# A decoder kernel on one core: causal attention's softmax division moved behind its mixing product, and half of the linear attention laid between graph attention's heads

## The chip, the cores and the metric

One core of a Trainium2 chip runs the whole program. The metric is the device time of one execution in microseconds, lower is better. The engines are TensorE (PE in the profile; PEld is its weight load), VectorE (DVE), ScalarE (ACT), GpSimd (POOL) and SyncE (SP, which issues the loads). Each runs its own instructions in order and waits on semaphores for the others.

## The reference, cut to what matters

Two post-norm decoder layers on x of 4 sequences x 256 tokens x 256 channels:

```python
x = layernorm(x + linear_attention(x))        # 16 heads of 16, features elu+1, divided by the sum of the keys
x = layernorm(x + graph_attention(ctx, x))    # 8 heads, two layers
x = layernorm(x + ternary_swiglu(x))          # weights rounded to -1, 0, 1 times their mean
x = layernorm(x + causal_attention(x))        # 16 heads of 16
x = layernorm(x + latent_attention(x, ctx))
x = layernorm(x + mixture_of_experts(x))      # top 2 of 8
# causal_attention, for each sequence and head:
scores = where(causal, -inf, q @ k.T / sqrt(16))
out = softmax(scores, axis=-1) @ v            # then @ Wo.T
```

## The kernel before

All tokens live in SBUF as 8 tiles of 128 (a *pair* p is 4 tiles, 512 tokens). The program is written engine by engine: every engine has a function for each stage, and loops of numbered steps k lay the pieces of several heads over one another. Nothing reorders them; the order is the written one, and semaphores (`a_` linear attention, `b_` graph attention, `c_` SwiGLU, `d_` causal attention, `fo_` the folding of weights) tie the engines together. The eight PSUM banks are handed on by `claim(bank, freed_by)`, which makes TensorE wait until the bank's last reader is through.

**Linear attention** is `project_in`, then `linear_attention(p)` and `linear_out(p)`: key-value products (L413), numerators and denominators (L422), VectorE's masks (L1309) and division (L1321 to L1324), transposes, ScalarE's copy `at0`, and the output product (L368). Pair 0 stands ahead of the first graph features. Pair 1 stands behind `edge_sums(0)` and ahead of `stage_b`.

**Graph attention** is `stage_b`, 64 head-halves at one a step. In step k TensorE forms `edge_sums(k + 2)` (L483, L484), turns the probabilities of k - 3 (L349), and every fourth step mixes (L505). ScalarE does the leaky ReLU (L974) and the exponentials (L986); VectorE the mask with the row minimum (L1359), the reciprocal (L1350) and the move of the turned block (L1368); GpSimd divides the probabilities (L1777). Three further jobs are laid into the steps by tables. `FOLDS` puts products of later weights on TensorE ("g", "b", "c": L583, L594, L606). `TERNARY_STEPS` rounds SwiGLU's weights on VectorE (L1413), from a comparison that GpSimd has made (L1767, L1786, `below`). `FEATURE_STEPS` makes the next features. The folds' weights are loaded over the raw SwiGLU weights, once all nine ternary pieces are done (semaphore `quant`).

**Causal attention** is `stage_d`: 32 steps of two heads (8 steps a sequence), and a tail. In step k TensorE forms `scores(k + 1)` (L672), turns the probabilities of k - 2 (6 transposes, L349), and every second step `mix(j)` multiplies four heads by the values (L695), into bank 5. VectorE masks the scores and finds the row minimum (L1536), takes the reciprocal of the row sums (L1550), moves every other turned head (L1556), and every fourth step moves bank 5 into `atd` (L1562). ScalarE takes the exponentials with their row sums (`accum_out`, L1107) and moves the other turned heads. GpSimd multiplies the probabilities by the reciprocals (`divide`, L1804), and only then may they be turned (`d_norm`). Between these lies the preparation of the next sequence: query-key products (L627), rotary rotation on VectorE (`rotate`), rounding on ScalarE (`rounded`), the rounding's rest on VectorE (`rest`, L1513), transposes, and moves by ScalarE. `out_pieces(b)` (L379) makes sequence b's output. Steps 0, 8, 16 and 24 begin a sequence.

Of the kernel before, what the change touches and what calls it, by code (L numbers as in the profile page):

```python
# [35 lines left out]
P = 128  # L36
# [22 lines left out]
RESIDUAL_STEPS = {2 * DP: (0, 0), 3 * DP: (0, 1), 3 * DP + 6: (1, 0)}  # L59
# [6 lines left out]
FOLDS = {22: (0, "g", 0, 6), 23: (0, "g", 1, 7), 30: (0, "b", 0, 4), 31: (0, "b", 1, 4), 32: (0, "b", 2, 4),  # L66
# [3 lines left out]
TERNARY_STEPS = {4: (0, 0), 6: (0, 1), 7: (0, 2), 9: (1, 0), 10: (1, 1), 12: (1, 2), 13: (2, 0), 14: (2, 1), 15: (2, 2)}  # L70
# [10 lines left out]
def build_decoder(nc, x, x_t, ctx_rows, ctx_t, wa, gat_w0, gat_w1, gat_a, gat_b, ffn1, ffn3, ffn2,  # L81
# [3 lines left out]
    with ctx:  # L85
# [105 lines left out]
        fmin, a_tok, at0 = carve(A1, 8256, 3, 512), carve(A1, 9792, 2, D), carve(A1, 10816, 2, PT)  # L191
# [7 lines left out]
        nmin_d, sum_d = sb("nmin_d", [P, 6, 2]), sb("sum_d", [P, 6, 2])  # L199
# [44 lines left out]
        sum_ps, sums_done, abs_done, below_done, quant = (sem("c_" + n) for n in "sum_ps sums abs below quant".split())  # L244
# [93 lines left out]
        def _(pe):  # L338
# [65 lines left out]
            def linear_attention(p):  # L404
# [12 lines left out]
                for tt in range(TPP):  # L417
                    ps = claim(tt, (a_tok_done, TPP * p + tt + 1))
                    if tt % 2 == 0:
                        pe.wait_ge(kvm_done, 2 * p + tt // 2 + 1)  # L420
# [1533 lines left out]
```

## Time and profile before

| | us |
|---|---|
| median of 3 runs (703.20 to 708.74) | 704.27 |
| the profiled execution | 706.91 |
| its span, first to last instruction | 704.9 |
| TensorE busy in the span | 613.6 (87%) |
| VectorE busy | 499.3 (71%) |
| ScalarE busy | 395.6 (56%) |
| GpSimd busy | 281.0 (40%) |

The span is 2.0 us shorter than the profiled execution's time, and that execution lies 2.6 us above the median. Positions below are microseconds from the span's start. Graph attention's steps take the span from 63 to 208, causal attention's from 282 to 403.5. A busy TensorE is one with a matmul in flight, not one at its peak.

### The profile page before, as it was taken

The numbers are of one execution on the slowest core, as the hardware profiler recorded it, in microseconds if no ns is written. First come the engines' busy times: TensorE is split into PE (matmuls) and PEld (weight loads), VectorE is DVE, ScalarE is ACT, GpSimd is POOL, SyncE is SP. The second block draws the span as 40 slices with busy tenths as digits, with TensorE's granted clock in tenths as the row PEclk, the third lists the DMA queues.
The fourth block names the chain that finished last, engine by engine and source line by source line (L and its number), as shares of the span: only waits on it lengthen the run. The fifth ranks groups of instructions, "written<-read, shape, count | busy, mean of one in ns | idle before, by whom it ended". The sixth has DMA issues, their size and how long they took to land.

```text
span 704.9 us, 13376 instructions
## 1 busy us (share of the span) xinstructions
PE 613.6 (87%) x4374; PEld 489.1 (69%) x4374; DVE 499.3 (71%) x1532; ACT 395.6 (56%) x1176; POOL 281.0 (40%) x450
## 2 busy tenths in 40 slices
PE   6968669999876978787978879999999999999992
PEld 2546547888764864556656658888787788888882
DVE  1675998898978555878878468787888576445446
ACT  1522677887953336789797446655466474333230
POOL 0025786565652000446495273444455321222001
PEclk9978898999989999999998959999999999999997
DMA  8600015030003004000000000000001111000001
GB/s 236 232 1 0 2 27 182 18 106 1 1 1 150 1 0 175 6 2 1 1 1 2 1 1 1 1 2 2 1 1 47 46 46 46 1 1 1 1 0 60
DMA packets 7545, 24.82 MB, mean 35 GB/s; under 512 B 2125, under 2 KB 3085, under 8 KB 6861
## 3 DMA queue, kind: packets, MB, share of 16 engines
q1 hardware_dynamic: 7477, 23.97, 10.5%
q8 instruction: 36, 0.59, 0.3%
q14 instruction: 32, 0.26, 0.1%
HBM read 22.92 MB, written 1.05 MB: 34 GB/s over the span
## 4 chain that ended last, share of the span: by engine, by line
PE 61%; DVE 19%; ACT 9%; issue 7%; POOL 2%; DMA 1%; DVEq 0%; POOLq 0%; SPq 0%; ACTq 0%
PE bank L869 12%; PE bank L349 9%; PE bank L882 6%; PE bank L802 4%; PE bank L759 4%; PE bank L778 3%; PE bank L818 3%; DVE A L1359 3%; ACT A L1107 2%; PE bank L557 2%; ACT A L986 2%; DVE stat L1254 2%; PE bank L400 2%; DVE A L1368 2%; PE bank L570 2%
## 5 line engine op out<-in xcount | busy, mean ns | idle before, releaser
L349 PE MATMUL bank<-ident,A 128*128 128x128 f32 x864 | 127.7, 287 | 33.9 <-POOL A L1777 13.0
L349 PEld LDWEIGHTS bank<-ident,A 128*128 128x128 f32 x864 | 100.7, 147 | 53.3 <-issue 20.9
L1777 POOL TENSOR_SCALAR A<-A 128x256 f32<-128x256 f32 x128 | 83.4, 662 | 49.7 <-DVE A L1350 48.3
L1129 ACT ACTIVATE A<-bank,A 128x256 f32<-128x256 f32 x128 | 58.9, 472 | 55.6 <-DVE A L1587 55.6
L1804 POOL TENSOR_SCALAR A<-A 128x256 f32<-128x256 f32 x128 | 59.2, 479 | 66.1 <-DVE A L1581 65.5
L1804 POOL TENSOR_SCALAR A<-A,sum_d 128x128 f32<-128x128 f32 (+1 forms) x128 | 57.6, 468 | 62.5 <-DVE sum_d L1550 62.4
L869 PE MATMUL bank<-RF 128*128 128x512 f32 x288 | 67.7, 390 | 0.0
L1754 POOL TENSOR_SCALAR veps<-mean_var 128x4 f32<-128x4 f32 x12 | 3.7, 310 | 160.3 <-DVE mean_var L1257 160.1
L986 ACT ACTIVATE A<-A 128x256 f32<-128x256 f32 x128 | 63.5, 500 | 0.0
L869 PEld LDWEIGHTS bank<-RF 128*128 128x128 f32 x288 | 53.3, 188 | 10.6
L1107 ACT ACTIVATE A<-A,nmin_d 128x128 f32<-128x128 f32 (+1 forms) x128 | 56.6, 453 | 5.3 <-DVE nmin_d L1536 5.2
L1669 DVE TENSOR_TENSOR A<-A,bank 128x512 f32<-128x512 f32 x32 | 21.9, 688 | 52.9 <-ACT A L1175 28.0
L974 ACT ACTIVATE A<-bank 128x512 f32<-128x512 f32 x64 | 37.8, 592 | 37.2 <-PE bank L484 30.3
L1175 ACT ACTIVATE A<-bank 128x512 f32<-128x512 f32 x32 | 19.0, 598 | 69.8 <-PE bank L869 69.8
L1359 DVE CUSTOM_DVE_ANT_0 A<-A 128x256 f32<-128x256 f32 x128 | 50.7, 432 | 4.5 <-ACT A L974 4.3
L1536 DVE CUSTOM_DVE_ANT_0 A<-bank,tri 128x128 f32<-128x128 f32 (+1 forms) x128 | 38.4, 351 | 16.7 <-PE bank L672 10.0
L1587 DVE TENSOR_REDUCE A<-bank 128x2 f32<-128x512 f32 x64 | 42.7, 674 | 5.8 <-PE bank L778 5.7
L920 ACT ACTIVATE A<-bank 128x128 f32<-128x128 f32 (+3 forms) x42 | 16.4, 428 | 51.8 <-PE bank L400 20.6
L1594 DVE COPY A<-bank 128x512 f32<-128x512 f32 x64 | 41.2, 682 | 5.1 <-PE bank L349 5.1
L1368 DVE COPY A<-bank 128x512 f32<-128x512 f32 x64 | 43.7, 684 | 0.3 <-PE bank L349 0.2
L483 PE MATMUL bank<-R,RA 104*128 104x256 f32 x128 | 41.2, 342 | 2.4 <-issue 1.5
L1812 POOL TENSOR_TENSOR RF<-MW,RF 128x1536 fp32r<-128x1536 f32 (+1 forms) x8 | 21.4, 2670 | 52.4 <-ACT RF L920 52.4
(183 smaller groups left out, 1522.5 us busy)
## 6 DMA issues: line engine op xcount, KB each, us to landing
MW<-moe_dram SPq DMA_DIRECT2D x8, 768.0 KB, 4.4
MW<-ffn_dram SPq DMA_DIRECT2D x3, 768.0 KB, 17.8
MW<-m_q_dram SPq DMA_DIRECT2D x2, 1024.0 KB, 7.7
MW<-m_o_dram SPq DMA_DIRECT2D x1, 2048.0 KB, 8.1
MW<-m_kcq_dram SPq DMA_DIRECT2D x2, 768.0 KB, 7.4
XT<-x_t_dram SPq DMA_DIRECT2D x2, 512.0 KB, 5.5
X<-x_dram SPq DMA_DIRECT2D x1, 1024.0 KB, 15.0
out_dram<-X SPq DMA_DIRECT2D x2, 512.0 KB, 2.6
```

Of the source, the lines that this page charges most:

```text
L349: return pe.transpose(dst, src, ident[:])
L483: pe.matmul(to, sel_r[:, h, :], rows[:, j * S:(j + 1) * S], start=True, stop=False)
L869: last = pe.matmul(ps[:], w_[:, part, c, mc * P:(mc + 1) * P], x_[:, c, :], start=(i == 0), stop=(i == 5))
L882: last = pe.matmul(ps[:, (tt % 2) * D:(tt % 2 + 1) * D], g_[:, (2 * u + mc) % 4, tt * P:(tt + 1) * P], w_[:, 2, mc, :], start=(i == 0), st ...
L986: last = act.activation(pb[:, n % 4, s * S:(s + 1) * S], eb[:, n % 2, s * S:(s + 1) * S], ACT.Exp, bias=nmax_b[:, n % 4, s:s + 1], scale=-1.0,
L1107: last = act.activation(pd[:, n % 6, o:o + w], ns_d[:, n % 3, o:o + w], ACT.Exp, bias=nmin_d[:, n % 6, s:s + 1], scale=-1.0, accum_out=sum ...
L1129: last = act.activation(pe_[:, n % 6, s * S:(s + 1) * S], bank[n % 3][:, s * S:(s + 1) * S], ACT.Exp, bias=nmax_e[:, n % 6, s:s + 1], accu ...
L1359: last = dve.tensor_tensor_reduce(eb[:, n % 2, s * S:(s + 1) * S], nl[:, n % 2, s * S:(s + 1) * S], mask[lp % 2][:, 2 * j + s, :], 1.0, BI ...
L1368: dve.tensor_copy(ptb[n // 4 % 2][:, n % 4, :], bank[2 + n % 2][:]).then_inc(b_ev, 1)
L1587: dve.tensor_reduce(nmax_e[:, n % 6, :], bank[n % 3][:].rearrange("p (s n) -> p s n", s=2), AX.X, ALU.max, negate=True).then_inc(e_max, 1)
L1777: last = pool.tensor_scalar(w, w, sum_b[:, n % 4, s:s + 1], 1.0, ALU.mult, ALU.mult)
L1804: last = pool.tensor_scalar(w, w, sums[:, n % ring, s:s + 1], 1.0, ALU.mult, ALU.mult)
```

## The change

- **Causal attention.** Exponentials no longer give row sums. They are turned undivided as soon as they are there (`d_exp`). `mix(j)` gets eight more matmuls, with a block of ones (`one_d`) in place of the values, so that bank 5 holds the mixed heads in its first 256 columns and each row's sum, spread over the head's 16 rows, in the next 256. Every fourth step ScalarE copies all 512 columns to `mix_d`, and VectorE divides (`divide_mixed`: a reciprocal of 128 columns, a product) in two halves in the two steps that follow.
- VectorE's reciprocals of the row sums and GpSimd's divisions are gone. VectorE's `rest` and `context_rope` move to GpSimd. `out_pieces(2)` moves from step 29 to 33, and the residual that reads it from 30 to 34. The set-up of `vp` on GpSimd waits for the normalized x of the second block instead of its output.
- **Graph attention.** Pair 1's linear attention moves into steps 0 to 8 (`second_half` on TensorE). The ternary pieces move from steps 4 to 15 to steps 12 to 28, and make their own comparison on VectorE. The folds move behind them.

```diff
-RESIDUAL_STEPS = {2 * DP: (0, 0), 3 * DP: (0, 1), 3 * DP + 6: (1, 0)}
+RESIDUAL_STEPS = {2 * DP: (0, 0), 3 * DP: (0, 1), 4 * DP + 2: (1, 0)}
-FOLDS = {22: (0, "g", 0, 6), 23: (0, "g", 1, 7), 30: (0, "b", 0, 4), 31: (0, "b", 1, 4), 32: (0, "b", 2, 4),
-         33: (0, "b", 3, 4), 35: (0, "c", 0, 5), 36: (0, "c", 1, 5), 38: (0, "c", 2, 6), 39: (0, "c", 3, 6),
+FOLDS = {33: (0, "g", 0, 4), 34: (0, "g", 1, 5), 36: (0, "b", 0, 5), 37: (0, "b", 1, 5), 38: (0, "b", 2, 5),
+         39: (0, "b", 3, 5), 40: (0, "c", 0, 6), 41: (0, "c", 1, 6), 43: (0, "c", 2, 4), 44: (0, "c", 3, 4),
...
+TERNARY_STEPS = {12 + 2 * n: (n // 3, n % 3) for n in range(9)}
...
+            def second_half(k):
+
+                if k == 0:
+                    key_values(1)
+                elif k < 3:
+                    numerators(1, 2 * k - 2)
+                    numerators(1, 2 * k - 1)
+                elif k < 5:
+                    turn_tokens(1, 2 * k - 6)
+                    turn_tokens(1, 2 * k - 5)
+                elif k < 9:
+                    attention_out(1, k - 5)
...
-                        pe.wait_ge(d_norm, n + 1)
+                        pe.wait_ge(d_exp, n + 1)
...
-                        claim(5, (d_fin, j // 2 + 1))
+                        claim(5, (d_mixed, j // 2 + 1))
...
+                    for kt in range(2):
+                        for n in range(4 * j, 4 * j + 4):
+                            q = 32 * (n % 4)
+                            last = pe.matmul(bank[5][q:q + 32, S + kt * P:2 * S], one_d[:, e, :],
+                                             ptd[:, n % 8, kt * S:kt * P + S], start=False,
...
+                    if k == 4:
+                        linear_out(1)
...
+                    if k >= 8 and k % 4 == 0:
+                        g = (k - 8) // 4
+                        act.wait_ge(d_av, 2 * g + 2)
+                        if g >= 2:
+                            act.wait_ge(d_fin, 2 * g - 2)
+                        copy(mix_d[:, g % 2, :, :], bank[5][:].rearrange("p (a n) -> p a n", a=2)).then_inc(d_mixed, 1)
...
-                                                      bias=nmin_d[:, n % 6, s:s + 1], scale=-1.0,
-                                                      accum_out=sum_d[:, n % 6, s:s + 1])
+                                                      bias=nmin_d[:, n % 6, s:s + 1], scale=-1.0)
...
+                    if k == 0:
+                        mask_values(1)
+                    if 1 <= k < 5:
+                        divide_tokens(1, k - 1)
-                    if k == 2:
+                    if k == 9:
                         norm_stats(0, 1)
-                    if k == 5:
+                    if k == 12:
                         norm_scale(0, 1)
...
+                under = below[k // 4 % 2][:, k % 4 * n:(k % 4 + 1) * n]
+                link(dve.tensor_scalar(under, raw[i][:, a:b], neg_half[:, i:i + 1], 1.0, ALU.is_lt, ALU.mult))
...
+                dve.reciprocal(mix_d[:, g % 2, 1, t], mix_d[:, g % 2, 1, t]).then_inc(d_rec, 1)
+                dve.wait_ge(d_rec, n + 1)
+                dve.tensor_tensor(atd[:, g % 4, t], mix_d[:, g % 2, 0, t], mix_d[:, g % 2, 1, t], ALU.mult).then_inc(d_fin, 1)
...
-            pool.wait_ge(y_ready, 2 * TILES)
-            pool.memset(vp, 0.0).then_inc(d_zero, 1)
+            pool.wait_ge(x_ready, 2 * TILES)
+            pool.memset(one_d[:], 0.0)
+            link(pool.memset(vp, 0.0))
...
-            divide(0, 5 * AH // 2, d_rec, d_norm, pd, sum_d, 6, ((0, P), (P, 3 * P)), per=2)
...
+            for T in range(4):
+                rest(T)
+            context_rope()
```

The order in which the instructions stand, at three places. First TensorE at the head of `stage_b`: the rows behind the second `edge_sums`. Before, these are edge sums, step after step (L483, L484):

```order
L368 MATMUL bank7<-WA,A1 128x256 x3
L483 MATMUL bank1<-R1,RA 128x256 [waits a_tok]
L484 MATMUL bank1<-RA,R1 128x256
L483 MATMUL bank1<-R1,RA 128x256
L484 MATMUL bank1<-RA,R1 128x256
L483 MATMUL bank0<-R1,RA 128x256 [waits a_tok]
```

After, where edge sums are L497 and L498, pair 1's key-value products (L405) and its numerators (L414) stand between them:

```order
L498 MATMUL bank0<-RA,R1 128x256
L405 MATMUL bank6<-A0 128x136 [waits a_v,a_feat,b_trow]
L405 MATMUL bank6<-A0 128x136 x3
L405 MATMUL bank7<-A0 128x136 [waits a_v,a_feat,b_ft]
L405 MATMUL bank7<-A0 128x136 x3
L497 MATMUL bank1<-R1,RA 128x256 [waits b_lr]
L498 MATMUL bank1<-RA,R1 128x256
L497 MATMUL bank1<-R1,RA 128x256
L498 MATMUL bank1<-RA,R1 128x256
L414 MATMUL bank4<-A0 128x136 [waits a_kvm,a_at]
```

The whole chain of pair 1 that stood ahead of the first of these edge sums now waits inside the steps. Second, TensorE at the end of step 5 of `stage_d`. Before, two heads are turned (L349, waiting for the division, `d_norm`), in other steps followed by a mix, and then the next scores:

```order
L349 MATMUL bank3<-ident,A1 128x128 [waits d_evd,d_norm]
L349 MATMUL bank3<-ident,A1 128x128 x2
L349 MATMUL bank4<-ident,A1 128x128 [waits d_eva,d_norm]
L349 MATMUL bank4<-ident,A1 128x128 x2
L672 MATMUL bank1<-RD 128x256 [waits d_max,d_qkt,d_v]
```

After, in step 5, the turns (L353) wait for the exponentials, and the mix (L711) is followed by the sums (L717):

```order
L353 MATMUL bank3<-ident,A1 128x128 [waits d_evd,d_exp]
L353 MATMUL bank3<-ident,A1 128x128 x2
L353 MATMUL bank4<-ident,A1 128x128 [waits d_eva,d_exp]
L353 MATMUL bank4<-ident,A1 128x128 x2
L711 MATMUL bank5<-E1,A1 32x256 [waits d_eva,d_evd,fo_es]
L711 MATMUL bank5<-E1,A1 32x256 x3
L711 MATMUL bank5<-E1,A1 32x128 x4
L717 MATMUL bank5<-E1,one_d 32x256 x4
L717 MATMUL bank5<-E1,one_d 32x128 x4
L688 MATMUL bank2<-RD 128x256 [waits d_max]
```

Each mix is twice as many matmuls, ahead of the next scores. Third, VectorE in step 9, from the move of a turned head through the rotation of the next tile (L1495 to L1505) to the first mask of step 10. Before:

```order
L1550 RECIPROCAL sum_d<-sum_d 128x4 [waits d_exp]
L1556 COPY E1<-bank3 128x384 [waits d_av,d_pt]
L1495 TENSOR_TENSOR A1<-bank6,rope 128x512 [waits d_rope,d_qk_ps]
L1497 TENSOR_TENSOR A1<-bank6,rope 128x32x8 x2
L1505 TENSOR_TENSOR A1<-A1 128x512 [waits d_lo,d_hi,d_t1]
L1536 ISA A1,nmin_d<-bank2,tri 128x128 [waits d_exp,d_s]
```

After, with the rotation at L1520 to L1530 and the mask at L1559:

```order
L1575 COPY E1<-bank3 128x384 [waits d_av,d_pt]
L1538 RECIPROCAL mix_d<-mix_d 128x128 [waits d_mixed]
L1540 TENSOR_TENSOR E1<-mix_d 128x128 [waits d_rec]
L1520 TENSOR_TENSOR A1<-bank6,rope 128x512 [waits d_rope,d_qk_ps]
L1522 TENSOR_TENSOR A1<-bank6,rope 128x32x8 x2
L1530 TENSOR_TENSOR A1<-A1 128x512 [waits d_lo,d_hi,d_t1]
L1559 ISA A1,nmin_d<-bank2,tri 128x128 [waits d_exp,d_s]
```

The small reciprocal is gone, and a half of the division stands ahead of the rotation and of the next mask.

## Rows read from the trace of the kernel before

**Rows 1.** Busy time by engine in stretches of both stages (TensorE's clock after POOL).

```profile
core 0: us, PE busy (x) PEld busy (x) DVE busy (x) ACT busy (x) POOL busy (x), PEclk, DMA share, GB/s
...
51.20:139.03 87.83, 71.18 (x487) 56.35 (x488) 72.62 (x265) 56.88 (x178) 59.57 (x69) 0.88 0.16 46
68.30:108.90 40.60, 28.13 (x182) 20.30 (x183) 39.56 (x139) 28.11 (x90) 30.92 (x39) 0.85 0.11 27
139.03:183.16 44.13, 43.67 (x397) 36.44 (x396) 37.44 (x143) 37.96 (x119) 27.89 (x42) 1.00 0.14 43
283.50:311.20 27.70, 21.99 (x156) 15.60 (x156) 20.14 (x94) 24.64 (x89) 13.27 (x31) 0.94 0.00 1
311.20:340.90 29.70, 25.32 (x206) 18.66 (x202) 24.52 (x104) 24.41 (x90) 15.47 (x33) 0.94 0.01 2
340.90:366.60 25.70, 22.30 (x200) 16.44 (x196) 20.64 (x91) 23.75 (x89) 19.83 (x37) 1.00 0.01 2
366.60:381.10 14.50, 11.46 (x88) 8.30 (x88) 12.38 (x61) 11.38 (x41) 9.85 (x22) 0.76 0.00 1
381.10:403.50 22.40, 19.15 (x182) 15.26 (x178) 13.05 (x49) 12.27 (x46) 7.72 (x19) 1.00 0.01 2
```

**Rows 2.** VectorE in order of time, 51 to 69 us.

```profile
54.43 0.51 DVE L1309 TENSOR_TENSOR A<-bank,block_mask 128x136 f32<-128x136 f32 x2 [3.22 <-PE bank L413]
...
68.33 0.43 DVE L1359 CUSTOM_DVE_ANT_0 A<-A 128x256 f32<-128x256 f32 x1 [4.35 <-ACT A L974]
```

**Rows 3.** VectorE's groups by line and shape (busy us, mean ns).

```profile
L1550 DVE RECIPROCAL sum_d<-sum_d 128x4 f32<-128x4 f32 x32 | 5.5, 172 | 0.8
...
L1413 DVE SCALAR_TENSOR_TENSOR ternary<-MW,half_scale,WCa 128x512 fp32r<-128x512 f32 x6 | 4.4, 737 | 0.0
...
L1322 DVE RECIPROCAL A<-A 128x16 f32<-128x16 f32 x8 | 2.0, 253 | 0.3
L1333 DVE TENSOR_SCALAR A<-X 128x1024 f32<-128x1024 f32 x2 | 1.4, 680 | 0.1
```

**Rows 4.** TensorE in order of time, graph attention's steps with folds.

```profile
117.04 1.57 PE L583 MATMUL bank<-MW 64*96 64x64 f32 x16
...
144.62 1.00 PE L606 MATMUL bank<-A,MW 128*128 128x64 f32 x8
145.45 0.61 PE L349 MATMUL bank<-ident,A 128*128 128x128 f32 x4
146.38 1.00 PE L606 MATMUL bank<-A,MW 128*128 128x64 f32 x8
...
147.90 1.07 PE L505 MATMUL bank<-A 128*32 128x256 f32 x16
```

**Rows 5.** VectorE in order of time, the same four normalizations twice.

```profile
224.07 3.69 DVE L1271 TENSOR_SCALAR X<-R,mean_var,rstd 128x256 f32<-128x256 f32 x4 [0.31 <-POOL rstd L1755]
...
254.49 1.38 DVE L1271 TENSOR_SCALAR X<-R,mean_var,rstd 128x256 f32<-128x256 f32 x4
```

**Rows 6.** GpSimd's groups by line and shape.

```profile
L1786 POOL TENSOR_SCALAR WCa<-MW,neg_half 128x512 f32<-128x512 f32 x3 | 7.3, 2433 | 0.0
...
L1824 POOL TENSOR_TENSOR WCr<-WCa,RF 128x512 fp32r<-128x512 f32 x4 | 5.1, 1279 | 0.3
```

**Rows 7.** TensorE in order of time, steps 7 and 8 of causal attention.

```profile
309.67 0.82 PE L349 MATMUL bank<-ident,A 128*128 128x128 f32 x6
310.42 0.86 PE L695 MATMUL bank<-E,A 128*32 128x256 f32 x16
311.21 0.50 PE L672 MATMUL bank<-RD 64*128 64x256 f32 x4
311.64 1.99 PE L627 MATMUL bank<-WA,XT 128*128 128x512 f32 x4
```

**Rows 8.** VectorE in order of time: the first rest, and the last move.

```profile
272.93 1.29 DVE L1513 TENSOR_TENSOR A<-A 128x512 f32<-128x512 f32 x2 [0.54 <-ACT A L920]
...
401.06 0.42 DVE L1562 COPY E<-bank 128x256 f32<-128x256 f32 x1 [1.32 <-PE bank L695]
```

**Rows 9.** ScalarE's copy of 512 PSUM columns (group by line).

```profile
L974 ACT ACTIVATE A<-bank 128x512 f32<-128x512 f32 x64 | 37.8, 592 | 37.2 <-PE bank L484 30.3 <-DVE A L1359 6.8
```

More of the change, by code:

```diff
@@ L415, in linear_attention @@
                     last.then_inc(kva_ps, 1)
[L417 to L420, printed above, removed]
-                    for c in range(2):
-                        last = pe.matmul(ps[:, c * NV:(c + 1) * NV], qf[p][:, c, tt * P:(tt + 1) * P],
-                                         kvm[:, tt // 2, c, :], start=True, stop=True)
-                    last.then_inc(nd_ps, 1)
@@ L1522, in stage_d @@
                 norm_scale(2, 1)
-                for T in range(2):
-                    rest(T)
-                for k in range(DP * B + 5):
+                for k in range(DP * B + 7):
                     b, i = k // DP, k % DP
@@ L1698, in _ @@
             stage_a(1)
-            linear_attention(0)
+            mask_values(0)
+            for tt in range(TPP):
+                divide_tokens(0, tt)
             dve.wait_ge(consts_ready, 1)
@@ L1763, in _ @@
             inverse_std(0, 0)
-            pool.wait_ge(sums_done, 1)
-            for i, w in enumerate(raw[0:2]):
-                pool.tensor_scalar(below[i % 2][:, 0:w.shape[1]], w, neg_half[:, i:i + 1], 1.0, ALU.is_lt, ALU.mult)\
-                    .then_inc(below_done, 1)
             for k in range(GN + 3):
@@ L1791, in _, with divide @@
             inverse_std(1, 1)
-            pool.wait_ge(y_ready, 2 * TILES)
-            pool.memset(vp, 0.0).then_inc(d_zero, 1)
+            pool.wait_ge(x_ready, 2 * TILES)
+            pool.memset(one_d[:], 0.0)
+            link(pool.memset(vp, 0.0))
+            for e in range(2):
+                last = pool.memset(one_d[:, e, e * AD:(e + 1) * AD], 1.0)
+            last.then_inc(d_zero, 1)
             inverse_std(2, 0)
             inverse_std(2, 1)
-            def divide(first, end, reciprocals, divided, probs, sums, ring, spans, per=1):
+            def divide(first, end, reciprocals, divided, probs, sums, ring, spans):
                 for n in range(first, end):
-                    pool.wait_ge(reciprocals, n // per + 1)
+                    pool.wait_ge(reciprocals, n + 1)
                     for s, (a, b) in enumerate(spans):
@@ new lines, in split_folded @@
+            def split_folded():
+                pool.wait_ge(fo_cs, 4)
+                pool.wait_ge(d_hi, TILES)
+                pool.wait_ge(d_lo, TILES)
+                for q in range(4):
+                    c, w = q // 2, slice(q % 2 * 512, (q % 2 + 1) * 512)
+                    link(pool.tensor_copy(wc_hi[:, c, w], WC[:, c, w]))
+                    last = pool.tensor_tensor(wc_lo[:, c, w], WC[:, c, w], wc_hi[:, c, w].bitcast(F32), ALU.subtract)
+                last.then_inc(wc_split, 1)
```

226 lines of the change are left out of this document (110 added, 116 removed), and 4 rows, old and new, of the table FOLDS.

## The prediction

> **What bounds the kernel now.** I read busy times by stretch first [rows 1]. The stretches are cut at the start of VectorE's reciprocal in graph attention's steps 33 (139.03) and 54 (183.16), and of the scores that open causal attention's steps 0, 8, 16, 24 and 28 (283.5 to 381.1); 403.5 is the end of its last output product. The reader is to see which engine has no gap left. From 68.3 to 108.9 us, graph attention's first steps, that is VectorE (39.56 of 40.60 us busy). From 139.0 to 183.2, where the folds lie, it is TensorE (43.67 of 44.13, clock 1.00). Causal attention has no such engine: in steps 16 to 23 (340.9 to 366.6) ScalarE is busy for 23.75 of 25.70 us and TensorE for 22.30. So I looked at single waits next. VectorE's largest gaps before graph attention gets going come from pair 1's linear attention: 3.22 us for the key-value products, 4.35 us for the second edge sums, which stand behind pair 1's output product [rows 2]. Last I took the length of each kind of piece, as the distance between one start and the next.
>
> **Linear attention into the turns.** From 51.2 to 139.0 VectorE is busy for 72.62 of 87.83 us [rows 1], so 15.2 us are idle. Its work for pair 1 stays; what can go is the idle time. Two gaps I expect to remain: the masks must wait for the key-value products (about 2.4 us, bounded by the 3.22 of [rows 2]), and ScalarE, which runs in order, holds back exponentials in step 4 while it waits for the turned tokens (about 2 us, bounded by nothing and the 4.35 us gap). That leaves 4.5 us idle of 15.2: 10.7 us off. VectorE gains the nine comparisons. Their cost is not in the trace. The nearest rows are 0.34 us (half of a 1024-column tensor_scalar, 0.680) and 0.74 us (the ternary step itself, 512 columns) [rows 3]; with a link wait of some 0.1 and now and then a wait for GpSimd, which divides probabilities meanwhile, I take 0.65, nearer the upper row: 9 x 0.65 = 5.9 us (bounds 3 and 8). Two things come back: the normalization of pair 0 and three masks ran beside GpSimd's long comparisons and took longer than elsewhere; I put 2 us on that, bounded by 0 and the 2.3 us by which a blocked group of four normalizations stretched (3.69 against 1.38 [rows 5]). Sum to step 33: -10.7 + 5.9 - 2.0 = **-6.8 us** (bounds -12 and 0).
>
> The folds give part of that back. Before, two "g" products (1.5 us each, [rows 4]) and three "b" products (0.84 each: 144.62 to 145.45, for the same 16-row form) stood ahead of step 33; now they stand in steps 33 to 53, where TensorE had 0.46 us free [rows 1]. 2 x 1.5 + 3 x 0.84 = 5.5 us. By pieces, those 21 steps hold 21 x 1.18 (turn and edge sums 0.93, from 145.45 to 146.38; a quarter of a mix of 1.0 [rows 4]) + 16.1 of folds + 5.2 of features = 46.1 us, and the old ones 40.6, which took 44.1. If the old 3.5 us of gaps are filled, 46.1 is the end, +2; if they stay, +5.5. Middle: **+3.9 us**. Stage together: **-2.9** (-10 to +5).
>
> **Second block's set-up.** GpSimd's memset of `vp` ran while VectorE normalized pair 1: 3.69 us for what elsewhere takes 1.38 [rows 5]. Now the memset starts behind those four. TensorE was itself 0.6 us short of waiting for it: **-0.6 us** (-2.3 to 0).
>
> **Causal attention.** The doubled mix costs what the mix costs, 0.79 us (310.42 to 311.21 [rows 7]): same row count, same columns. There are 16, so +12.6 us on TensorE; nothing else leaves TensorE. What leaves are GpSimd's division and the row-sum reads of ScalarE, so the question is how much idle time of TensorE goes.
> - Start: the first `rest` took VectorE 1.29 us [rows 8] and stood right ahead of TensorE's first transposes. On GpSimd 512 columns take 1.28 (subtraction), at worst 2.43 (comparison) [rows 6]; twice that is 2.6 or 4.9. **+1.3** (0 to +3.6).
> - Steps 0 to 7 (27.7 us): two more mixes, 1.6 us, against a ScalarE that was busy for 24.64 of these and now has less. **-0.5** (-2 to +1.6).
> - Steps 8 to 15 and 16 to 23 now hold the same work. The second took 25.7 at clock 1.00 with TensorE busy for 22.3 [rows 1]. Four more mixes make 25.5 busy, or 28.9 if no gap closes. VectorE decides: steps 8 and 9 rotate tiles, steps 9 and 10 now divide. A reciprocal of 128 columns I work out from two rows: 4 columns 172 ns, 16 columns 253 ns [rows 3], so 6.75 ns a column and 1.01 us; with its wait and the product (0.25) 1.35 us a half. That stands ahead of the rotation and so ahead of step 10's mask, for which the next scores wait: about 1.4 us of TensorE in each eight steps. I take 28 for both: **-1.7 and +2.3** (-4.2 to 0; -0.2 to +3.2).
> - Steps 24 to 27 (14.5 us, clock 0.76): VectorE's chain of residual, statistics, normalization sets them; it gains two divisions, and TensorE two mixes, against a shorter wait at the start. **0** (-4 to +2).
> - Steps 28 to the end: four more mixes, 3.2 us, against gaps of 22.4 - 19.15 = 3.3 [rows 1], some of which came from the output product that moves: **+2** (0 to +3.2).
> - Behind the last mix stood a copy of 0.42 us [rows 8]; now stand a ScalarE copy of 0.59 [rows 9] and two halves of 1.35, with nothing to hide them, since the output product needs both: **+2.9** (+2.3 to +3.6).
>
> GpSimd's `rest`, `context_rope` and weight splits I cost at nothing later: its 128 divisions are gone, and each `rest` has a step or more before TensorE turns that tile. Without this cover a tile costs up to 3.6 us.
>
> Sum: +1.3 - 0.5 - 1.7 + 2.3 + 0 + 2 + 2.9 = **+6.3 us**.
>
> **All together** -2.9 - 0.6 + 6.3 = +2.8. The profiled execution (706.91, 2.0 of it outside the span) becomes 709.7; it stood 2.6 above the median, so against the median of 704.27 I say **707.1 us**.
>
> The ternary comparison meets a rule that speaks against it. In these steps GpSimd divides probabilities nearly all the time (30.92 of 40.60 us busy [rows 1]), and a GpSimd memset did stretch VectorE's normalizations [rows 5]. The Trainium skill says (SBUF — State Buffer, section "Who interferes with whom") that a VectorE tensor_scalar in a two-port mode and a GpSimd operation share a port pair, that whoever starts first keeps it for the whole instruction and the other blocks fully. The rows agree for a memset; no row shows it for these two kinds. By that rule the comparison itself would wait, and the sum would be the last rival's.
>
> **Rivals.**
> 1. *TensorE's gaps were ScalarE's and GpSimd's doing, and close.* For it: ScalarE's 23.75 of 25.70. Causal attention then takes the low side: +1.3 - 1.5 - 4 + 0 - 2 + 1 + 2.9 = -2.3. The fold steps fill likewise, +2, so the stage gives -4.8. With -0.6: 704.3 - 7.7 = **696.6**. Decided where steps 16 to 23 take under 26 us.
> 2. *Slower: VectorE's reciprocal halves take the place of GpSimd's division as what TensorE waits for.* Each half stands in front of a rotation or a mask, no gap of TensorE closes, and the sums are paid in full: 12.6 + 1.3 + 2.9 = 16.8, less the 3.5 us by which steps 8 to 15 lose VectorE's `context_rope`: +13.3. With -2.9 and -0.6: **714.1**. It decides from the point where steps 8 to 10 hold more VectorE than TensorE work.
> 3. *The linear attention isn't hidden.* TensorE runs in order; if turns wait behind each `a_tok`, the 10.7 us shrink to 7: **711**.
> 4. *Comparisons block on GpSimd.* Each waits for up to a division pair and holds one back: 9 x 0.6 more, **712.5**.
>
> **How the numbers follow.** About 1% (7 us) is what a measurement of this kernel can tell from no change. Forecast 0.40, rival 1 0.25, rival 2 0.19, rival 3 0.10, rival 4 0.06. Rival 1 lies over 1% below the median, rivals 2 and 4 over 1% above, the forecast and rival 3 within. So faster 0.25, same 0.50, slower 0.25. The range, 696 to 715, reaches past rival 1 by a little and past rival 2, and leaves the far ends of both.
>
> **What would show it.** Step 33's reciprocal near 132 us, step 54's near 180; TensorE without a gap between. Causal attention's two middle sequences of eight steps near 28 us each, with TensorE waiting for VectorE's minimum in their third step. A gap of some 3 us on TensorE ahead of the last output product. GpSimd nearly idle. I am wrong if the sums take less than a mix, if steps 16 to 23 stay at 25.7, or if step 33 comes no sooner.

## The result, and the profile after

The changed kernel takes 709.96 us (median, 709.63 to 711.58) where the kernel before took 703.74 beside it: a ratio of 1.0079, with a 95% interval of 1.0050 to 1.0109. Its profiled execution took 709.63 us (span 707.8).

The two traces, cut at the same events (the reciprocals and scores that [rows 1] are cut at; the last cut is the first scores of latent attention):

| stretch | before | after | difference | predicted |
|---|---|---|---|---|
| start to step 33's reciprocal | 139.0 | 129.5 | -9.5 | -6.8 |
| to step 54's | 44.1 | 47.0 | +2.9 | +3.9 |
| to step 65's | 24.6 | 26.4 | +1.8 | 0 |
| to causal attention's step 0 | 75.7 | 75.9 | +0.2 | +0.7 |
| its steps 0 to 7 | 27.7 | 24.9 | -2.8 | -0.5 |
| steps 8 to 15 | 29.7 | 29.2 | -0.4 | -1.7 |
| steps 16 to 23 | 25.8 | 27.5 | +1.7 | +2.3 |
| steps 24 to 27 | 14.5 | 15.6 | +1.1 | 0 |
| step 28 to latent attention | 22.3 | 30.7 | +8.3 | +4.9 |
| the rest | 301.4 | 301.1 | -0.3 | 0 |
| span | 704.9 | 707.8 | +2.9 | +2.8 |

One stretch of one and the same kernel can differ by up to 1.6 us between executions (e1 below), so single small differences in this table say little.

The stretches of the changed kernel, as in [rows 1] (a second number behind an engine is its count of instructions; TensorE's clock stands after POOL); the last row is causal attention as a whole:

```profile
core 0: us, PE busy (x) PEld busy (x) DVE busy (x) ACT busy (x) POOL busy (x), PEclk, DMA share, GB/s
50.40:129.51 79.11, 64.99 (x441) 50.15 (x442) 73.06 (x273) 56.64 (x177) 41.56 (x64) 0.89 0.07 17
129.51:176.49 46.98, 46.58 (x432) 39.76 (x430) 37.88 (x143) 38.59 (x120) 27.89 (x42) 1.00 0.31 99
278.76:303.71 24.95, 21.45 (x189) 15.35 (x190) 18.27 (x85) 20.82 (x55) 10.59 (x12) 1.00 0.01 2
303.71:332.93 29.22, 26.43 (x268) 19.12 (x265) 22.50 (x91) 22.18 (x58) 5.32 (x4) 1.00 0.01 2
332.93:360.44 27.51, 24.71 (x264) 18.36 (x261) 20.95 (x88) 22.17 (x58) 12.74 (x12) 1.00 0.01 2
360.44:376.01 15.57, 11.85 (x124) 8.23 (x120) 13.15 (x55) 8.93 (x23) 1.26 (x2) 0.89 0.01 2
376.01:406.66 30.65, 23.03 (x244) 18.22 (x241) 18.18 (x54) 14.22 (x36) 0.00 (x0) 0.94 0.00 1
278.76:406.66 127.90, 107.46 (x1072) 79.27 (x1073) 93.06 (x370) 88.32 (x230) 29.91 (x30) 0.97 0.01 2
```

Up to step 33 VectorE is now idle for 6.0 of 79.1 us, before for 15.2 of 87.8. GpSimd, busy for 66 us of causal attention before, is busy for 29.9 there, and ScalarE for 88.3 instead of 96.5. Yet the stage is 7.9 us longer. What TensorE waited for in it says why. The kernel before, TensorE's waits from 283.5 to 403.6 us (total, times, longest):

```profile
PE bank L672 <- DVE nmin_d L1536: 10.4, 9, 2.6
PE bank L349 <- DVE E L1556: 2.6, 4, 0.8
PE bank L349 <- ACT RD L920: 1.6, 2, 0.9
...
```

and the changed kernel, from 278.8 to 406.9:

```profile
PE bank L688 <- DVE nmin_d L1559: 8.7, 8, 2.0
PE bank L353 <- ACT RD L945: 3.3, 5, 0.8
PE bank L372 <- DVE E L1540: 3.2, 1, 3.2
PE bank L781 <- DVE RF L1494: 1.7, 1, 1.7
PE bank L353 <- ACT E L945: 1.5, 2, 1.3
PE bank L781 <- DVE RD L1506: 1.4, 1, 1.4
...
```

All groups together are 20.0 us before and 21.2 after, and in neither list stands GpSimd. Its division, which the change takes away, was nothing that TensorE waited for, and in this stage of the trace before no other engine waited for GpSimd either. The sums, 16 of 0.65 to 0.76 us each (from their start to that of what stands behind them), did not make the waits shorter. TensorE's busy time grows by 7.2 us and not by these some 12: the mix itself is through in 0.67 us instead of 0.79, which takes off some 2 us, and the rest goes with the clock, 0.97 in this stage and 0.94 before.

Two of the new waits are easy to read. In step 9, VectorE's half of the division stands ahead of the rotation, and that ahead of step 10's row minimum (L1559), for which the next scores wait. The changed kernel, all engines in order of time:

```profile
306.96 0.94 DVE L1538 RECIPROCAL mix_d<-mix_d 128x128 f32<-128x128 f32 x1
...
307.94 0.29 DVE L1540 TENSOR_TENSOR E<-mix_d 128x128 f32<-128x128 f32 x1
...
308.15 0.68 DVE L1520 TENSOR_TENSOR A<-bank,rope 128x512 f32<-128x512 f32 x1
...
310.14 0.28 DVE L1559 CUSTOM_DVE_ANT_0 A<-bank,tri 128x128 f32<-128x128 f32 x1
...
310.92 0.50 PE L688 MATMUL bank<-RD 64*128 64x256 f32 x4 [1.44 <-DVE nmin_d L1559]
```

That is 1.44 us, and 1.45 in the next sequence. Behind step 28 it is ScalarE's copy of the mix. ScalarE and TensorE in order of time:

```profile
371.17 1.21 PE L353 MATMUL bank<-ident,X 128*128 128x128 f32 x8 [0.66 <-DVE KVT L1501]
...
374.95 1.13 PE L717 MATMUL bank<-E,one_d 128*32 128x256 f32 x16
...
376.16 0.60 ACT L945 ACTIVATE mix_d<-bank 128x512 f32<-128x512 f32 x1 [4.77 <-PE bank L717]
...
376.65 1.08 ACT L945 ACTIVATE RF<-bank 128x512 fp32r<-128x512 f32 x2
377.61 0.51 ACT L945 ACTIVATE E<-bank 128x384 f32<-128x384 f32 x1
378.26 0.52 PE L353 MATMUL bank<-ident,A 128*128 128x128 f32 x3 [1.26 <-ACT E L945]
...
380.88 0.36 PE L781 MATMUL bank<-RF,WCr 128*128 128x256 f32 x1 [1.67 <-DVE RF L1494]
```

ScalarE waits 4.77 us for the sums of the group. Behind that copy on its queue stand two moves of turned tokens (RF), which latent attention's queries need and whose transposes (L353, ident,X) were through at 372.4, and the move of a turned head (E). TensorE then waits 1.26 us for the head and 1.67 us for what VectorE makes of those tokens. No run moved the copy, so that it is the copy that holds them back is read from this trace and not tested.

### The profile page after: what moved, and what is told of

It reads as the page before. It is cut to its first block, busy times and chain, and to the rows that moved or that the text cites. A ratio compares the mean times of both kernels' runs of the same rounds, so it can differ in the third digit from the quotient of the medians.

```text
span 707.8 us, 13646 instructions
## 1 busy us (share of the span) xinstructions
PE 619.3 (87%) x4630; PEld 492.9 (70%) x4630; DVE 497.6 (70%) x1509; ACT 388.5 (55%) x1056; POOL 231.4 (33%) x344
## 4 chain that ended last, share of the span: by engine, by line
PE 67%; DVE 18%; ACT 6%; issue 6%; POOL 2%; DMA 1%; DVEq 0%; POOLq 0%; SPq 0%; ACTq 0%
PE bank L891 12%; PE bank L353 11%; PE bank L904 6%; PE bank L824 4%; PE bank L781 4%; PE bank L800 3%; PE bank L572 3%; PE bank L840 3%; DVE A L1391 2%; DVE A L1400 2%; PE bank L393 2%; PE bank L642 2%; DVE stat L1285 2%; PE bank L519 2%; PE bank L585 1%
## 5 line engine op out<-in xcount | busy, mean ns | idle before, releaser
L353 PE MATMUL bank<-ident,A 128*128 128x128 f32 x864 | 127.5, 286 | 34.2 <-POOL A L1783 12.9
L353 PEld LDWEIGHTS bank<-ident,A 128*128 128x128 f32 x864 | 100.8, 147 | 53.8 <-POOL A L1783 19.4
L1559 DVE CUSTOM_DVE_ANT_0 A<-bank,tri 128x128 f32<-128x128 f32 (+1 forms) x128 | 38.9, 353 | 29.8 <-PE bank L688 19.9
L1140 ACT ACTIVATE A<-A,nmin_d 128x128 f32<-128x128 f32 (+1 forms) x128 | 48.3, 472 | 6.4 <-DVE nmin_d L1559 6.3
L497 PE MATMUL bank<-R,RA 104*128 104x256 f32 x128 | 41.7, 345 | 1.5 <-issue 1.5
L1825 POOL TENSOR_TENSOR A<-A 128x512 f32<-128x512 f32 x16 | 20.7, 1315 | 57.6 <-ACT A L945 57.6
```

What stands on the lines that cost most here:

```text
L353: return pe.transpose(dst, src, ident[:])
L497: pe.matmul(to, sel_r[:, h, :], rows[:, j * S:(j + 1) * S], start=True, stop=False)
L1140: last = act.activation(pd[:, n % 6, o:o + w], ns_d[:, n % 3, o:o + w], ACT.Exp, bias=nmin_d[:, n % 6, s:s + 1], scale=-1.0)
```

## The experiments

**e1, the kernel before once more.**

> The kernel before, unchanged, to see which stretch holds the 2.6 us by which its profiled execution (706.91) lay above its median. If that execution was slow in graph attention, step 33's reciprocal comes near 136.5 us here instead of 139.0, and of the 4.9 us that graph attention seems to gain only 2.3 are real. If it was slow after causal attention, the stages up to 403.5 us stay where they were and the end comes 2.6 us sooner. If the excess lies outside all stages (spread), no stretch of eight steps differs by over 0.5 us.

It took 704.71 us. Step 33 stands at 139.01, as in the first trace, so graph attention was not slow there. The difference sits in single stretches, and each time with the clock. Its windows for steps 8 to 15 and for the stretch ahead of causal attention:

```profile
310.88:339.12 28.24, 23.86 (x204) 17.28 (x201) 24.50 (x104) 24.04 (x90) 15.48 (x33) 1.00 0.01 2
209.07:283.21 74.14, 60.97 (x369) 45.84 (x367) 46.60 (x106) 31.38 (x56) 7.85 (x10) 0.98 0.20 79
```

The same steps took 29.70 us at clock 0.94 in [rows 1], with 25.32 of TensorE work instead of 23.86; the second stretch took 75.7 us at 0.95. The stretch to step 65 went the other way (25.9 us at 0.80 against 24.6 at 0.86). So one execution differs from another of the same kernel by 1.3 to 1.6 us in a stretch. None of the expected readings holds as written.

**e2, the graph attention part alone; e3, the causal attention part alone.** e2 has the first of these two changes of the diff ahead, e3 the second (each with all that belongs to its part):

```diff
+            def second_half(k):
+                if k == 0:
+                    key_values(1)
...
-                        pe.wait_ge(d_norm, n + 1)
+                        pe.wait_ge(d_exp, n + 1)
```

> Only the graph attention part (linear attention of pair 1 in the turns, ternary pieces with their own comparison, folds moved); causal attention as before. Theory: this part gains by itself what the traces show up to step 65, 4.9 us, less at most the 2.6 us that the profiled execution of before was slow: 699 to 702 us, ratio 0.993 to 0.997. Rival: the gain is eaten before causal attention by what follows (folds late, TensorE full), 703 to 705, ratio 1.00.

> Only the causal attention part; graph attention as before. Theory: it costs what the traces show between the end of graph attention and the end of causal attention, 7.9 + 0.2 us: 711 to 713 us, ratio 1.010 to 1.013; of this 8.3 us fall behind step 28. Rival: the earlier start of causal attention in the changed kernel is what makes its tail late (the tail waits for something with a fixed time, such as a load or the folded weights), then alone it costs 4 us or less, 706 to 708.

e2: 699.17 us, ratio 0.9925 (0.9896 to 0.9953). e3: 715.79 us, ratio 1.0159 (1.0125 to 1.0192). The two parts add up: -0.75% and +1.59% make +0.84%, and the whole change has +0.79%. e2 lies at the edge of what its theory said, e3 above it: causal attention alone costs 11.2 us by the medians, not 8.1. Its trace has 130.2 us for the stage where the changed kernel's has 127.9, with TensorE's clock at 0.94 against 1.00 in steps 0 to 7 and at 0.90 against 0.94 behind step 28. The rival is out: e3's tail is no artefact of an earlier start, from step 28 to latent attention it takes 31.9 us.

**e4, the last product's first pieces wait for the first halves alone.**

```diff
-                    pe.wait_ge(d_fin, 4 * (b + 1))
                     for piece in pieces:
+                        pe.wait_ge(d_fin, 4 * b + 3 + piece // 2)
```

> The changed kernel, but the output product's pieces for the first 128 tokens of a sequence wait only for the first halves of the divisions. Theory: the wait of 3.22 us ahead of the last output product shrinks by the second half (0.94 + 0.29, with its hand-over 1.2 us), and the product runs at full clock again (1.9 instead of 3.47 us): 2.0 to 2.7 us off, 707.3 to 708, ratio to before 1.004 to 1.006. Rival 1: the low clock stays, as TensorE still waits 2 us: 1.2 us off, 708.8. Rival 2: the start of latent attention hangs on GpSimd's normalization and weight splits, and nothing comes off: 710, ratio 1.008.

708.87 us, 1.0066 (1.0039 to 1.0092). The wait shrank from 3.22 to 2.03 us, but the product still took 2.85 us at a clock of 0.78, and the scores behind it began at a clock of 0.50. That is rival 1 by the trace; the interval overlaps with the changed kernel's, so the times alone don't tell.

**e9, the wait ahead of the last product filled.**

```diff
+                for _ in range(24):
+                    transpose(bank[3][:, 0:P], ident[:])
                 out_pieces(B - 1, range(4))
```

> The changed kernel with 24 transposes of the identity into a free bank (24 x 0.125 = 3.0 us at full clock) in TensorE's 3.22 us wait ahead of the last output product; they add nothing to the result. Theory: that product takes 3.47 us instead of 1.9 because TensorE's clock fell while it waited, so with the wait filled it takes 1.9 and latent attention's first scores come 1.5 us sooner: ratio to before 1.005 to 1.007. Rival: the product is slow for another reason (its operands are written at that moment), it stays at 3.4 us, and the time stays at 1.008.

708.35 us, 1.0051 (1.0028 to 1.0074), in number as the theory has it, though this interval too overlaps with the changed kernel's. TensorE at the end of the changed kernel, and then of e9:

```profile
403.26 3.47 PE L372 MATMUL bank<-WA,E 128*128 128x256 f32 x8 [3.22 <-DVE E L1540]
406.66 0.38 PE L800 MATMUL bank<-RF,RD 64*128 64x256 f32 x2
```

```profile
403.89 2.84 PE L353 MATMUL bank<-ident 128*128 128x128 f32 x24
407.18 1.99 PE L372 MATMUL bank<-WA,E 128*128 128x256 f32 x8 [0.45 <-DVE E L1542]
409.10 0.38 PE L802 MATMUL bank<-RF,RD 64*128 64x256 f32 x2
```

From the product's start to the scores it is 3.40 us behind the open wait (granted clock 0.56) and 1.92 behind the filled one (1.00). The operands are the same, so the rival is out: the 24 transposes that add nothing gain 1.5 us in that place.

**e5, sums left out; e6, reciprocals left out; e10, both.**

```diff
-                    for kt in range(2):
+                    for kt in range(2 if j < 2 else 0):
                         for n in range(4 * j, 4 * j + 4):
...
-                dve.reciprocal(mix_d[:, g % 2, 1, t], mix_d[:, g % 2, 1, t]).then_inc(d_rec, 1)
-                dve.wait_ge(d_rec, n + 1)
```

> The changed kernel with the sums by ones left out from the third mix on (the division then reads the sums of the first two mixes; the output is not the reference's). 14 x 0.76 = 10.6 us of TensorE work go. Theory: causal attention's loss is the sums, paid where TensorE has no gap to take them in, and mostly behind step 16 (1.7 us in steps 16 to 23, 3 behind step 28, some in between): 5 to 8 us come off, ratio to before 0.997 to 1.001. Rival 1, the sums are paid in full: 10.6 us off, ratio 0.993. Rival 2, VectorE's halves and the order of ScalarE's copies set the pace, the sums lie in gaps: under 3 us off, ratio 1.004 or more.

> The changed kernel with the reciprocals of the division left out (VectorE multiplies the mix by the sums; the output is not the reference's). 16 x 0.98 = 15.7 us of VectorE work go. Theory: TensorE waits for VectorE's division only behind the last mix, where two reciprocals are 1.9 us and the low clock of the last output product up to 1.5 more: 2 to 4 us off, ratio 1.002 to 1.005, and the stretches of eight steps before stay within 0.7 us. Rival (the prediction's rival 2): each half stands before a mask for which the next scores wait, so steps 8 to 27 get shorter as well, together 6 us or more off, ratio 0.999 or less.

> The changed kernel without sums by ones (from the third mix on) and without reciprocals, e5 and e6 in one; the output is not the reference's. It asks what an undivided mix could gain at all. If the two costs are independent, 0.42 + 0.77 % come off and the ratio is 0.996. If each hides behind the other (sums out of the way, VectorE's halves still hold the scores, and the other way round), more comes off than the sum, 0.991 or less, below the graph attention part alone (0.9925): then GpSimd's division did cost time before, and the change gives back more than it wins. If there was nothing to win, causal attention keeps a rest of 1 us or more above that of before and the ratio stays at 0.994 or above.

| | ratio | interval | off the change's 1.0079 | causal attention in the trace |
|---|---|---|---|---|
| changed | 1.0079 | 1.0050 to 1.0109 | | 127.9 us |
| e5, no sums | 1.0037 | 1.0013 to 1.0062 | 0.42% | 123.3 |
| e6, no reciprocals | 1.0002 | 0.9982 to 1.0021 | 0.77% | 122.8 |
| e10, neither | 0.9892 | 0.9861 to 0.9922 | 1.87% | 114.9 |

Both theories were wrong in size. Without the sums only 0.42% (3 us) comes off, where I expected 5 to 8; without the reciprocals 0.77% (5.4 us), where I expected 2 to 4. e5 so comes to the edge of its rival 2, and e6 near its rival: steps 8 to 15 and 16 to 23 get 1.0 us shorter each, steps 24 to 27 1.9. Together the two are worth more than their sum. With the sums gone, TensorE waits 10.0 us for row minima instead of 8.7; with the reciprocals gone 5.4, and TensorE's work remains. In e10 it is 7.1 us, the longest row of its waits in causal attention:

```profile
PE bank L688 <- DVE nmin_d L1557: 7.1, 6, 2.0
...
```

The expectation's reason for more than the sum was that each cost hides behind the other. The traces show something else. In steps 8 to 23 the two simply add up: 2.9 us come off without the sums, 2.0 without the reciprocals, 4.9 without both. The excess lies behind step 23, where it is 1.7, 3.2 and 8.1, and there the clock differs. Steps 24 to 27 of e5 and then of e10, with the same TensorE work:

```profile
359.28:374.48 15.20, 11.64 (x89) 8.78 (x89) 13.73 (x59) 9.27 (x23) 1.26 (x2) 0.78 0.00 1
355.09:367.00 11.91, 8.72 (x89) 6.34 (x90) 11.74 (x57) 8.92 (x23) 1.26 (x2) 1.00 0.00 1
```

Over the whole stage the same 850 matmuls keep TensorE busy for 101.0 us in e5 and for 96.5 in e10. So most of the excess goes with the clock, at least in these executions; that each cost hides behind the other is not shown.

e10 is also a bound on the idea: a division that cost neither sums nor reciprocals would give 114.9 us for the stage, against 120.0 and 118.5 in the two traces of before, so 3.6 to 5.1 us. Doing it costs 13.0. That GpSimd's division did cost time before, as the expectation has it for 0.991 or less, does not follow: the intervals of e10 and e2 (0.9925) overlap, no engine waited for GpSimd in that stage of the trace before, and VectorE too has less to do in e10's (79.9 us instead of 90.7).

**e7, e2 with the comparisons on GpSimd; e8, only the ternary pieces and the folds.** e7 brings back, on GpSimd, ahead of the steps:

```diff
+            for i, w in enumerate(raw[0:2]):
+                pool.tensor_scalar(below[i % 2][:, 0:w.shape[1]], w, neg_half[:, i:i + 1], 1.0, ALU.is_lt, ALU.mult)\
+                    .then_inc(below_done, 1)
```

and the third matrix's in steps 18 to 20. e8 is the kernel before with this and no more of the change:

```diff
+TERNARY_STEPS = {12 + 2 * n: (n // 3, n % 3) for n in range(9)}
...
+                link(dve.tensor_scalar(under, raw[i][:, a:b], neg_half[:, i:i + 1], 1.0, ALU.is_lt, ALU.mult))
```

> The graph attention part alone (as in e2), but with the ternary comparisons on GpSimd as before: two ahead of the steps, the third in steps 18 to 20. Theory: VectorE is busy for 40.67 of 41.11 us in steps 13 to 33, so the nine comparisons that it loses (9 x 0.51 = 4.6 us) come off nearly in full, less up to 2 us by which GpSimd's comparisons stretch VectorE's normalization: 695 to 697.5, ratio 0.986 to 0.990. Rival: GpSimd's comparisons (2.43 us for 512 columns, so about 7 each for the first two) hold back normalization and the first divisions, and the long third ones hold back steps 18 to 22: 699 or more, ratio 0.9925 or more.

> The kernel before with only the ternary pieces (late, own comparison) and the folds (moved behind them) of the change; linear attention of pair 1 stands ahead of the steps as before. Theory: this alone costs 4.6 us for the comparisons and some 3 to 4 behind step 33 for the folds, less up to 2 us of contention that goes: 5 to 7 us slower, ratio 1.007 to 1.010, which with e2 puts the move of the linear attention at 10 to 12 us. Rival: VectorE's longest waits are GpSimd's comparisons, so that it costs nothing (ratio 0.999 to 1.003), and the move of the linear attention is worth only 5.

e7: 705.79 us, 1.0024 (1.0004 to 1.0045), 1% above e2. My theory was that VectorE is full and would gain 4.6 us. It did not, and the time is the rival's: the first reciprocal of the steps came at 66.5 us instead of 58.6, and the way from there to step 33 took 69.9 us against 70.0 in e2. GpSimd in e7, then VectorE in e7:

```profile
50.23 5.47 POOL L1792 TENSOR_SCALAR WCa<-MW,neg_half 128x1536 f32<-128x1536 f32 x1
55.68 5.47 POOL L1792 TENSOR_SCALAR WEa<-MW,neg_half 128x1536 f32<-128x1536 f32 x1
```

```profile
50.79 11.15 DVE L1290 TENSOR_SCALAR X<-R,mean_var,rstd 128x256 f32<-128x256 f32 x4
```

and VectorE in the changed kernel, where no comparison runs:

```profile
50.75 1.38 DVE L1302 TENSOR_SCALAR X<-R,mean_var,rstd 128x256 f32<-128x256 f32 x4
```

Four normalizations take 1.38 us there. In e7 they began 0.56 us after GpSimd's first comparison. The first took 5.05 us and ended 0.14 us behind that comparison; the second began 0.08 us after GpSimd's second comparison, took 5.54 us and ended 0.15 us behind it (61.15 us); the other two took 0.40 us each.

e8: 710.04 us, 1.0085 (1.0057 to 1.0112), in number as the theory has it; against e2 the linear attention's move is worth 1.6%, 11 us. The theory's parts are not in the trace, where the comparisons cost nothing up to step 33. But e8's profiled execution (705.72 us) is the shortest of its own, and no trace shows what makes most of the others 4 to 6 us longer: step 33 at 137.8 us, 1.2 sooner than before, the two stretches behind it 4.4 us longer than in the first trace of before and 3.0 longer than in e1's.

**e11, e2 with four folds moved and the memset later; e12, e11 with waits filled.**

```diff
-         47: (1, "g", 0, 4), 48: (1, "g", 1, 5), 50: (1, "b", 0, 5), 51: (1, "b", 1, 5), 52: (1, "b", 2, 5),
-         53: (1, "b", 3, 5), 60: (1, "c", 0, 7), 61: (1, "c", 1, 7), 64: (1, "c", 2, 0), 65: (1, "c", 3, 0)}
+         47: (1, "g", 0, 4), 48: (1, "g", 1, 5), 54: (1, "b", 0, 5), 55: (1, "b", 1, 5), 56: (1, "b", 2, 5),
+         57: (1, "b", 3, 5), 60: (1, "c", 0, 7), 61: (1, "c", 1, 7), 64: (1, "c", 2, 0), 65: (1, "c", 3, 0)}
...
-            pool.wait_ge(y_ready, 2 * TILES)
+            pool.wait_ge(x_ready, 2 * TILES)
...
+FILLS = {1: (5, 18), 13: (7, 18), 25: (7, 12)}
+                    if k in FILLS:
+                        fill(*FILLS[k])
```

> The graph attention part alone (e2, ratio 0.9925), with the second set's b products of the folds four steps later (54 to 57 instead of 50 to 53), and the memset of the values' tile waiting for the normalized x of the second block. Theory: TensorE is busy for 46.6 of 46.98 us from step 33 to 54 and for 19.8 of 26.4 behind it, so 2 to 4 products (0.84 each) leave the full stretch and find gaps, 1 to 2 us off, and the normalization that takes 2.72 us for one tile beside the memset gives 0.6 to 2 back: 695.5 to 697.5, ratio 0.988 to 0.991. Rival: the steps behind 54 wait for VectorE's residual and normalization, and their TensorE gaps aren't where the products go: 699, ratio 0.9925.

> The kernel of e11 with six of TensorE's longest waits filled by transposes of the identity into a free bank, each a little shorter than its wait (20 in graph attention's step 59, 26 and 20 in SwiGLU, 18, 18 and 12 in causal attention's steps 1, 13 and 25); they add nothing to the result. Theory: e9 showed that a product behind a filled wait runs at full clock; the stretches behind these waits lose 1.3 to 1.6 us each to the lower clock in some or all executions, so 3 to 7 us come off e11's 0.9865: ratio 0.977 to 0.983, and causal attention's first eight steps take 26.2 us instead of 27.75. Rival: the work behind the waits isn't bound by TensorE (VectorE and ScalarE set the pace again a microsecond later), or the filling delays what comes behind it: ratio 0.985 or more.

e11: 695.99 us, 0.9865 (0.9835 to 0.9895). e12: 692.96 us, 0.9830 (0.9797 to 0.9862), the fastest of all and faster than both kernels; its interval and e11's overlap a little, so what the fills gain by the medians, 0.35%, is not certain. In e11 the stretch behind step 54 takes 23.8 us, in e2 27.2. The theory's reason for that is not borne out: step 33 to 54 takes 46.96 us in both, though the products have left it, and behind it e11 has 16 matmuls more and takes less time at a clock of 0.99 than e2 at 0.75 (e2's profiled execution, 703.02 us, is its longest). The stretch ahead of step 0 takes 78.3, in e2 77.0, so 2.1 us of it remain in that trace. In e12, of the stretch ahead of step 0 4.3 us go (73.9), 1.4 in steps 0 to 7 (26.3, expected 26.2), 0.9 in steps 24 to 27 (12.4); steps 8 to 15 took 29.2 instead of 28.2, so there the filling did not pay. TensorE in e11, ahead of and behind the wait in step 1, and the same place in e12:

```profile
284.54 0.69 PE L687 MATMUL bank<-RD 64*128 64x256 f32 x4 [2.38 <-DVE nmin_d L1566]
285.15 3.44 PE L649 MATMUL bank<-WA,XT 128*128 128x256 f32 x8
```

```profile
275.88 2.13 PE L354 MATMUL bank<-ident 128*128 128x128 f32 x18
...
280.21 0.50 PE L700 MATMUL bank<-RD 64*128 64x256 f32 x4 [1.18 <-DVE nmin_d L1581]
280.64 1.99 PE L662 MATMUL bank<-WA,XT 128*128 128x256 f32 x8
```

The same eight matmuls take 3.44 and 1.99 us.

## Why the prediction was right, and where it was wrong

The time fell into the range, the sign was right, and the size, +0.8%, is within the 1% called no change. That the sum gave 709.7 us for the profiled execution and that this took 709.63 is luck: its stages missed in both directions. By the medians of e2 and e3 graph attention gained 5.3 us (forecast 2.9) and causal attention lost 11.2 (forecast 6.3). And the last step, from the profiled execution to the median, failed.

- **From the profiled execution to the median.** I took the 2.6 us by which the execution of before lay above its median off both sides. The changed kernel's execution lies at its own median. e1 shows what such an excess is made of: stretches of 1.3 to 1.6 us that come and go between executions, here with the clock. So by medians the change costs 6.2 us, not 2.8.
- **Linear attention** (-10.7) was right in mechanism and near in size. Up to step 33 VectorE's idle time fell by 9.2 us (15.2 to 6.0), step 33 comes 9.2 us sooner in e2 than in e8, and by their medians the move is worth 11 us. The two waits that I expected to remain stand in the trace at 1.66 us (masks) and 1.75 (exponentials).
- **Comparisons** took 0.48 us each, 0.51 from start to start, not 0.65: +4.6, not +5.9. What came back was more than 2 us: counted from the same instruction on, VectorE's busy time up to step 33 rose only from 72.6 to 72.8 us, so nearly all of the 4.3 us of comparisons were returned, 1.3 of them by the normalizations (4.1 to 2.8) and 1.5 by the masks (26.6 to 25.1). e8 shows the same: step 33 comes no later with them. The term -6.8 was mis-sized and measured -9.5.
- **Folds**: +2.9 for +3.9; the 46.1 us added up by pieces are near the 46.97 measured (46.96 in e2). The 1.8 us behind step 54 were missing from the sum. One "b" product (1.00 us) does reach into that stretch, but the folds alone don't explain it: e7 has the same folds as e2. The stretch in e2 and then in e7:

```profile
175.57:202.76 27.19, 22.18 (x158) 18.64 (x151) 23.46 (x88) 17.92 (x58) 15.66 (x25) 0.75 0.01 1
182.99:207.85 24.86, 18.29 (x158) 15.06 (x151) 23.29 (x88) 17.68 (x58) 15.64 (x25) 0.93 0.00 1
```

  The same 158 matmuls are 22.2 us of work at clock 0.75 and 18.3 at 0.93. What the folds cost there is open.
- **Rival 4** (comparisons block on GpSimd) is not tested by the change: none of the nine runs beside a GpSimd instruction (the last one ended 0.2 to 1.6 us before, the next began 0.96 us after), since each stands ahead of the reciprocal for which GpSimd waits. The waits for GpSimd in my 0.65 us did not occur either. The rival's mechanism is seen in e7, on other instructions: 11.15 us for what takes 1.38. The Trainium skill's rule (SBUF — State Buffer, "Who interferes with whom") says that, with VectorE in a two-port mode, the later of the two is blocked for the whole instruction; the trace agrees.
- **The start of causal attention** (-0.6 and +1.3) measured +0.2, within what one execution differs from the next, and stays unresolved.
- **Steps 0 to 7** (-0.5) were mis-sized: 24.95 us at clock 1.00 here, in e5, e6 and e10, and 26.6 at 0.94 in e3, e4 and e9, against 27.7 to 27.8 in every trace that has the old causal attention without fills. So 1.2 us come off at the same clock and 2.8 with the clock.
- **Steps 8 to 23** were right in mechanism and in the price of the division: a half ahead of the rotation costs TensorE 1.44 and 1.45 us, predicted 1.4. The wait behind `context_rope` is gone; in the kernel before it was

```profile
328.92 0.79 PE L672 MATMUL bank<-RD 64*128 64x256 f32 x4 [2.64 <-DVE nmin_d L1536]
```

  Wrong was the base of steps 8 to 15. I took 29.7 us, at clock 0.94, beside 25.7 for the next eight steps, at 1.00. At 1.00 the kernel before takes 28.24 (e1), and the changed one 29.2 in all four traces that have the whole causal part with its sums (the changed kernel, e3, e4, e9). So the change costs 1.0 us there, and does not gain 1.7.
- **The doubled mix** was priced at twice 0.79 us. Mix and sums together take 1.43 us (0.67 and 0.76), so 16 of them add some 10 us, not 12.6.
- **Steps 24 to 27** (0) measured +1.1: 14.5 us and 15.6 in this pair of traces, 13.2 to 14.5 with the old causal attention and 15.0 to 15.6 with the new one.
- **Steps 28 to the end** is the stretch that failed most, +4.9 forecast and +8.3 measured. The step was "four more mixes, 3.2 us, against gaps of 22.4 - 19.15 = 3.3", from which I took +2. The gaps were waits for ScalarE and VectorE, not room. By the trace they grew because ScalarE's copy of the mix holds the moves behind it. Of the +8.3 us, the last wait is 2.7 (predicted 2.9), the sums 3.0 in full, the low clock of the last product 1.5, and the other waits 1.7; that sum is 0.6 too high, of which 0.5 are the four mixes, which take 0.67 us instead of 0.79.
- **Between forecast and rival 2.** The forecast let part of TensorE's gaps close (+6.3); rival 2 let none close (+13.3). e3 measured +11.2: for causal attention alone rival 2 is nearer. Its cause is half right. By the medians VectorE's reciprocals are worth 5.4 us (e6) and the sums 3 (e5); without both the stage is 13 us shorter (e10), and what exceeds the sum goes mostly with the clock behind step 23.

## What to carry to other kernels

Before an edit removes an engine's work, look whether the engine that sets the end waits for it anywhere: in causal attention TensorE never waited for GpSimd, and 36 us less GpSimd work took none of its waits away. Idle time that lies in waits is not room for more work: TensorE's waits were 20.0 us before and 21.2 after, and the stage grew by 7.9. When two added costs sit on different engines, take both out in one experiment too: singly they showed 0.42% and 0.77%, together 1.87%. And look at TensorE's clock by stretch before you call a difference of one or two microseconds a cost: the same steps of the same kernel took 28.24 us at 1.00 and 29.70 at 0.94.

## What the runs showed of the hardware that I had not expected

- TensorE's long wait was paid twice: behind 3.22 us of waiting, the output product took 3.40 us at a granted clock of 0.56, behind the same wait filled with transposes 1.92 at 1.00. In e12 six such fills raised the profiled execution's mean clock from e11's 0.954 to 0.965; the medians' gain, 0.35%, is within intervals that overlap.
- VectorE's reciprocal is dear by the column (the last row is one of the new comparisons):

```profile
L1538 DVE RECIPROCAL mix_d<-mix_d 128x128 f32<-128x128 f32 x16 | 15.1, 944 | 1.6 <-ACT mix_d L945 1.6
L1540 DVE TENSOR_TENSOR E<-mix_d 128x128 f32<-128x128 f32 x16 | 4.7, 292 | 0.5
L1454 DVE TENSOR_SCALAR WCa<-MW,neg_half 128x512 f32<-128x512 f32 x5 | 2.4, 477 | 0.0
```

  944 ns for 128 columns, where the product of the same shape takes 292. The 32 small reciprocals of before were 5.5 us together, these 16 are 15.1.
- Each of two GpSimd comparisons of 5.47 us held one VectorE normalization until it was through (e7: 5.05 and 5.54 us); the two behind them took 0.40 us each. So one GpSimd instruction behind another blocks VectorE a second time.
